# Attention heads stored raw in device memory and divided in transposed form, with a reordered gate and last stage

### Which function is being tuned?

```
x = x + attn(layernorm(x))     # softmax(q k^T * scale + pos_bias) v, 16 heads of 16, then Wout
x = x + xattn(layernorm(x))    # 16 heads of 64 over 64 context tokens, w_out, b_out
y = layernorm(x)
gates = softmax(y @ gate_w + gate_b); keep each token's top 2 of 8 experts
route = masked / (sum over batch + eps); each expert takes the top 512 positions of each batch
x = x + scatter_add(gelu(y[ids] @ W1[e] + b1[e]) @ W2[e] + b2[e])
```

### Which lines change?

The heads of a unit are copied reversed to `o_sb` by VectorE alone and stored from SyncE's queue, with their sums, in a tensor of device memory. ScalarE's copies, TensorE's turns, and the division of each unit are gone. In steps 5 to 7 SyncE loads the sums back, VectorE inverts them, and SyncE stores the inverses and loads them spread over the 16 rows of each head; the raw heads are loaded in transposed form into `lnT`, where GpSimd and VectorE multiply them by the inverses. The last head of each batch goes through memory after the loop. The projection is split by halves of its inner dimension. The gate logits of the last four tiles are computed from turned raw rows and scaled afterwards, the digit constants are made earlier, and the last normalisation's output moves to GpSimd. The selection is made in two halves. The masks of quarter 0 are products of TensorE as before; those of quarters 2, 1 and 3 are spread by DMA. The last product takes four tiles at a time in the first three quarters, and the products that kept TensorE busy ahead of the masks are left out.

```diff
+        plan = [("wo", 0), ("wo", 1), ("norm2", 0)] + [("wo", n) for n in range(2, 7)] + [("norm2T", 0), ("wo", 7), ("norm2", 1)]
...
-        plan += [("norm3", 3), ("gates", 0), ("norm3T", 3), ("gl", 3)]
+        plan += [("raw", 14), ("gl", 12), ("gl", 13), ("norm3", 3), ("raw", 15), ("gates", 0), ("gl", 14), ("gl", 15), ("gateT", 0)]
...
@@ -447,6 +469,54 @@
                 v = bass.AP(tensor=d_bound.tensor, offset=head * TOK + (u % 2) * S, ap=[[TOK, 1], [1, S]])
                 sp.dma_start(st_q[SHIFT_ROW:STACK, u, :], v).then_inc(stack_in[u], 16)
 
+            def store_heads(padded_head, b, o, done):
+
+                v = bass.AP(tensor=d_ho.tensor, offset=padded_head * (2 * DH * TOK) + b * S,
+                            ap=[[D, 4], [TOK, 2 * DH], [1, D]])
+                sp.dma_start(v, o_sb[:, o, :]).then_inc(done, 16)
+
+            def store_unit(it, u):
+
+                sp.wait_ge(heads_out, it * UNITS + u + 2)
+                store_heads(it * 2 + (u + 1) // 2, (u + 1) % 2, (u + 1) % 2, heads_stored[(u + 1) % 2])
+
+            def all_stored(unit):
+
+                for o in range(2):
+                    sp.wait_ge(heads_stored[o], 16 * (2 + (unit + o) // 2))
+
+            def load_raw(k, dst, chunk, rows, cols, done):
+
+                head = 1 + chunk * (H // CC) + rows.start // DH
+                v = bass.AP(tensor=d_ho.tensor, offset=(head * 2 + k) * DH * TOK + cols.start,
+                            ap=[[2 * DH * TOK, (rows.stop - rows.start) // DH], [TOK, DH], [1, cols.stop - cols.start]])
+                sp.dma_start(dst[rows, chunk, cols], v).then_inc(done, 16)
+
+            def load_sums(dst, head, n, width, done):
...
+            def spread_inverses(src, head, n, done, stored):
+
+                sp.wait_ge(inverted, stored)
+                v = bass.AP(tensor=d_inv.tensor, offset=head * TOK, ap=[[src.shape[1], src.shape[0]], [1, src.shape[1]]])
+                sp.dma_start(v, src).then_inc(inv_stored, 16)
+                sp.wait_ge(inv_stored, 16 * stored)
+                row = head % (H // CC) * DH
+                v = bass.AP(tensor=d_inv.tensor, offset=head * TOK, ap=[[TOK, n], [0, DH], [1, TOK]])
+                sp.dma_start(sums_T[row:row + n * DH, head // (H // CC), :], v).then_inc(done, 16)
+
+            def last_unit(b, done, stored):
+
+                sp.wait_ge(inverted, stored)
+                v = bass.AP(tensor=d_rec.tensor, offset=b * (2 * DH * S), ap=[[D, 4], [S, 2 * DH], [1, D]])
+                sp.dma_start(v, inv_unit[:, b, :]).then_inc(inv_stored, 16)
+                load_raw(0, lnT[:, :, :], 1, slice(P - DH, P), slice(b * S, (b + 1) * S), done)
+                sp.wait_ge(inv_stored, 16 * stored)
+                sp.dma_start(sums_T[P - DH:P, 1, b * S:(b + 1) * S], d_rec[b, DH:2 * DH, :]).then_inc(done, 16)
...
                     load_slab(eslab[:, u // 2, :], d_eline, u // 2, 0, ESLAB, eslab_in[u // 2])
-            with sp.Fori(0, STEPS - 1) as it:
+            def attention(it):
                 for u in range(UNITS):
                     if u % 2 == 1:
 
@@ -468,6 +538,36 @@
                         load_slab(eslab[:, u // 2, :], d_eline, it * 2 + 2 + u // 2, 0, ESLAB, eslab_in[u // 2])
                     sp.wait_ge(qk_done, it * TILES + TPB * (u + 1))
                     load_stack(it * 2 + 2 + u // 2, u)
+                    store_unit(it, u)
+
+            for o in range(2):
+                sp.sem_inc(heads_stored[o], 16)
+            with sp.Fori(0, STEPS - 3) as it:
+                attention(it)
+            all_stored(H - 1)
+            load_sums(sums_a, 0, H // 2, P, sums_in[0])
+            load_raw(0, lnT[:, :, :], 0, slice(0, P), slice(0, TOK), chunk_in)
+            attention(STEPS - 3)
+            spread_inverses(sums_a, 0, H // 2, chunk_in, 1)
+            attention(STEPS - 2)
+            store_unit(STEPS - 1, 0)
+            all_stored(2 * (H - 2) - 1)
+            load_sums(sums_b[0:96, :], H // 2, H // 2 - 2, P, sums_in[1])
+            load_raw(0, lnT[:, :, :], 1, slice(0, 96), slice(0, TOK), first_in)
+            store_unit(STEPS - 1, 1)
+            spread_inverses(sums_b[0:96, :], H // 2, H // 2 - 2, first_in, 2)
+            store_unit(STEPS - 1, 2)
+            all_stored(2 * (H - 1) - 1)
+            load_sums(sums_c, H - 2, 1, DH, sums_in[2])
+            load_raw(0, lnT[:, :, :], 1, slice(96, 112), slice(0, TOK), first_in)
+            store_unit(STEPS - 1, 3)
+            spread_inverses(sums_c, H - 2, 1, first_in, 3)
+            all_stored(2 * H - 2)
+            last_unit(0, first_in, 4)
+            sp.wait_ge(heads_out, STEPS * UNITS + 2)
+            store_heads(H, 1, 1, heads_stored[1])
+            all_stored(2 * H - 1)
+            last_unit(1, second_in, 5)
 
             sp.wait_ge(general_known, 1)
             with sp.If(sp.value_load(general[0:1, 0:1], min_val=0, max_val=1) > 0):
...
+                sp.dma_start(d_sel[:, cols], sel_b[0:P:8, cols]).then_inc(sel_out, 16)
+                sp.wait_ge(sel_out, 16 * (hf + 1))
+                for n in range(2 - hf, 4, 2):
+                    spread_flags(sp, n, 0)
+            for i, t in enumerate(out_order):
...
             for u in range(UNITS - 1):
                 stage(u // 2, u).then_inc(v_staged, 1)
 
-            def attention(it, last=False):
+            def scale(chunk, g):
+
+                cols = slice(g * 512, (g + 1) * 512)
+                pool.tensor_tensor(lnT[:, chunk, cols], lnT[:, chunk, cols], sums_T[:, chunk, cols], ALU.mult).then_inc(pool_scaled, 1)
+
+            def attention(it, last=False, scales=False):
...
-            with pool.Fori(0, STEPS - 1) as it:
+                    if scales and k % 2 == 1:
+                        pool.wait_ge(chunk_in, 32)
+                        scale(0, u)
+
+            with pool.Fori(0, STEPS - 2) as it:
                 attention(it)
...
+            i_ = ln_order.index(("norm3", 3))
+            after(pool, "norm3T", (1, 1))
+            for i in range(4):
+                pool.tensor_scalar(xn[:, i_ % 2, i, :], xt[:, 12 + i, :], mv[:, i, 0:1], ln_s[:, 2, i:i + 1],
+                                   ALU.subtract, ALU.mult).then_inc(ln_done if i == 3 else ln_tile, 1)
...
-            pool.tensor_scalar(equal, rr, r_s[:, 1:2], None, ALU.is_equal).then_inc(equal_done, 1)
+            for hf in range(2):
+                cols = slice(hf * 512, (hf + 1) * 512)
+                pool.tensor_scalar(equal[:, cols], rr[:, cols], r_s[:, 1:2], None, ALU.is_equal).then_inc(equal_done, 1)
...
-            def heads(o):
-                return act.activation(o_sb[:, o, :], ps[:, 6 + o, 0:D][:, ::-1], ACT.Copy).then_inc(heads_out, 1)
-
...
-                        u = g // TPB
-                        act.wait_ge(pv_done, it * TILES + TPB * (u + 1))
-                        heads((u - 1) % 2)
-            act.wait_ge(pv_done, (STEPS * UNITS + 1) * TPB)
...
-            def turn(wait, o):
-
-                pe.wait_ge(heads_out if o else dve_heads, wait)
-                for t in range(2):
-                    last = pe.transpose(ps[:, 6 + o, D + t * P:D + (t + 1) * P], o_sb[:, o, t * P:(t + 1) * P], ident[:, :])
-                last.then_inc(turned, 1)
-
...
                     weighted(it, i)
-                    if i % TPB == TURN_AT:
-                        turn(it * (UNITS // 2) + (i // SPAN + 1), (i // TPB + 1) % 2)
...
-            def project(b_, n):
-
-                for i in range(2):
-                    for c in range(CC):
-                        last = pe.matmul(b_[:, i * D:(i + 1) * D], lnT[:, c, (2 * n + i) * P:(2 * n + i + 1) * P],
-                                         woT[:, c, :], start=(c == 0), stop=(c == CC - 1), skip_group_check=True)
-                return last
-
-            pe.wait_ge(finished, STEPS * UNITS + 1)
-            end(turn_heads(job(pe, "oT", (0, 0)), 0, 0))
-            turn(STEPS * (UNITS // 2) + 1, 1)
-            for k, c in FIRST_TURNS[1:]:
-                end(turn_heads(job(pe, "oT", (k, c)), k, c))
+            def scaled(k):
+
...
+                    for c in range(CC):
+                        last = pe.matmul(b_[:, 0:E], ones[:, :], gw_sb[:, c, 0:E], start=(c == 0), stop=(c == CC - 1))
+                    end(last)
+                elif kind == "raw":
...
-            def second(t):
-
-                b_ = job(pe, "w2", t)
+            def second(tiles, ready):
+
+                banks = [job(pe, "w2", t) for t in tiles]
                 for m in range(NM):
-                    pe.matmul(b_[:, 0:D], hid[:, m, t * P:(t + 1) * P], w2[:, m, :], start=(m == 0), stop=False)
-                end(pe.matmul(b_[:, 0:D], sel_b[:, (t % TPB) * P:(t % TPB + 1) * P], b2p[:, t // TPB, :],
-                              start=False, stop=True))
+                    ready(m)
+                    for t, b_ in zip(tiles, banks):
+                        pe.matmul(b_[:, 0:D], hid[:, m, t * P:(t + 1) * P], w2[:, m, :], start=(m == 0), stop=False)
```

(146 more changed lines are left out.)

294 lines of the change are left out of this document (172 added, 122 removed).

### What did one profiled run look like?

The page is one execution under the profiler, slowest core; times in us unless marked ns, Lnnn a source line. Parts: engine busy times, 40 slices in busy tenths (PEclk is TensorE's granted clock), DMA queues, the critical chain, the costliest instruction groups (busy, mean ns, idle before and its releaser), DMA issues.

```text
span 594.9 us, 15144 instructions
## 1 busy us (share of the span) xinstructions
PE 562.0 (94%) x5584; PEld 331.1 (56%) x5584; DVE 455.0 (76%) x838; ACT 356.0 (60%) x454; POOL 266.3 (45%) x194
## 2 busy tenths in 40 slices
PE   8899998899999999999999999999999999978798
PEld 7784355444444444444444458457756778532486
DVE  3646623899999999999999977897897765678752
ACT  2543665999999999999999982233133332232000
POOL 3064662666666666666666646235145321000100
PEclk9799999999999999999999999999999999899999
DMA  9702555444444444444434201100000000000012
GB/s 239 237 11 85 184 171 174 133 150 145 147 143 146 147 146 145 147 145 146 142 129 137 86 2 43 35 1 0 0 2 2 0 1 1 2 0 1 10 62 72
DMA packets 30095, 53.06 MB, mean 89 GB/s; under 512 B 5900, under 2 KB 19004, under 8 KB 30060
## 3 DMA queue, kind: packets, MB, share of 16 engines
q1 hardware_dynamic: 28752, 52.36, 27.8%
q10 hardware_dynamic: 1308, 0.25, 0.4%
HBM read 43.88 MB, written 8.72 MB: 88 GB/s over the span
## 4 chain that ended last, share of the span: by engine, by line
PE 38%; SPq 27%; issue 15%; DVE 10%; DMA 6%; ACT 2%; POOL 2%; POOLq 1%; DVEq 0%; ACTq 0%
SPq L443 23%; PE ps L1110 6%; PE ps L1122 6%; PE ps L949 5%; PE ps L1164 5%; PE ps L974 4%; PE ps L992 3%; DMA side<-d_bound 3%; DMA big<-in_L_xattn_w_v_dram 2%; PE ps L1039 2%; DVE ring L1313 2%; SPq L453 2%; PE ps L835 1%; SPq L448 1%; PE ps L931 1%
## 5 line engine op out<-in xcount | busy, mean ns | idle before, releaser
L1313 DVE TENSOR_TENSOR ring<-ps,side 128x1024 f32<-128x1024 f32 x192 | 226.4, 1216 | 29.6 <-PE ps L974 27.4
L770 ACT ACTIVATE ring<-ring 128x1024 f32<-128x1024 f32 x192 | 192.5, 1056 | 4.5 <-DVE ring L1313 3.6
L580 POOL TENSOR_TENSOR ring<-ring,xn_f 128x1024 f32<-128x1024 f32 x64 | 153.5, 2399 | 89.4 <-ACT ring L765 89.4
L974 PE MATMUL ps<-side 97*32 97x512 bf16 x2048 | 139.7, 381 | 9.8 <-DMA side<-d_bound 5.0
L992 PE MATMUL ps<-ring,v_st 128*32 128x256 f32 x2048 | 133.3, 379 | 0.4 <-ACT ring L770 0.3
L992 PEld LDWEIGHTS ps<-ring,v_st 128*32 128x32 f32 x2048 | 61.5, 109 | 51.7 <-ACT ring L770 1.6
L974 PEld LDWEIGHTS ps<-side 97*32 97x32 bf16 x2048 | 47.2, 95 | 75.3 <-DVE ring L1313 15.7
L765 ACT ACTIVATE ring<-ps 128x1024 f32<-128x1024 f32 x64 | 64.8, 1013 | 2.8 <-PE ps L974 2.8
L637 POOL TENSOR_TENSOR ring<-ring,x_s 128x1024 f32<-128x1024 f32 x16 | 30.4, 1902 | 78.1 <-DVE x_s L1381 78.1
L804 ACT ACTIVATE ring<-ring 128x1024 f32<-128x1024 f32 x16 | 16.9, 1057 | 76.9 <-DVE ring L1409 76.9
L1122 PE MATMUL ps<-xvw,ring 128*128 128x256 f32 x256 | 57.9, 380 | 0.6 <-ACT ring L677 0.6
(11 more groups left out here) (205 smaller groups left out, 655.7 us busy)
## 6 DMA issues: line engine op xcount, KB each, us to landing
side<-d_line SPq DMA_DIRECT2D x16, 832.0 KB, 11.4
xn_f<-d_eline SPq DMA_DIRECT2D x16, 576.0 KB, 12.1
d_k<-side SPq DMA_DIRECT2D x8, 384.0 KB, 2.5
d_q<-ring SPq DMA_DIRECT2D x8, 384.0 KB, 2.6
side<-d_q SPq DMA_DIRECT2D x32, 96.0 KB
side<-d_k SPq DMA_DIRECT2D x32, 96.0 KB
xt<-in_x_dram SPq DMA_DIRECT2D x4, 512.0 KB, 12.7
side<-d_q SPq DMA_DIRECT2D x32, 64.0 KB
```

The source lines that it names most:

```text
L580: pool.tensor_tensor(r_, r_, eslab[:, u // 2, jt * P:jt * P + S], ALU.mult).then_inc(factor_done, 1)
L770: act.activation(r_, r_, ACT.Exp).then_inc(exp_done, 1)
L974: last = pe.matmul(ps[32 * c:32 * c + 32, 2 * slot_of[gi] + q, :], st_k[0:STACK, u, jt * P + 32 * c:jt * P + 32 * c + 32], st_q[0:STACK, u ...
L1313: dve.tensor_tensor(ring[:, g % TPB, :], ps[:, 2 * slot_of[g]:2 * slot_of[g] + 2, :].rearrange("p a b -> p (a b)"), slab[:, u // 2, at:at ...
```

### How long did it take before?

| what | value |
|---|---|
| measured time, median of 3 | 595.68 us (595.55 to 598.56) |
| profiled execution | 596.63 us, span 594.9 us |
| busy: TensorE, VectorE, ScalarE, GpSimd | 562.0, 455.0, 356.0, 266.3 us |
| TensorE's mean granted clock | 0.991 |
| bytes moved by DMA | 53.06 MB, 30095 packets |
| 120 to 340 us, inside the attention loop: TensorE, VectorE, ScalarE busy | 213.12, 209.13, 216.19 of 220 us |
| chain that ended last: SyncE's issue of the q and k stacks | 23% of the span |

### What happened to the run time?

New time over old: 1.0995, so slower.

The changed kernel takes 657.08 us (median of 4 runs, 651.84 to 659.73) against 596.95 us in the same runs. The ratio is 1.0995, 95% interval 1.091 to 1.1081: 60 us slower. The profiled execution took 659.73 us, its span is 658.0 us.

What follows compares the result with a forecast made beforehand. The prediction took SyncE's queue, as much as nearly full ScalarE, to set the attention loop's pace. It summed 595.7 + 30 (loop) - 18 (behind the loop) to about 607 us and predicted 605 us, range 573 to 618.

Steps and rivals of the forecast that it cites:

- SyncE's queue sets the loop's pace: Attention loop: SyncE issues stacks and slabs without a waiting gap, so whatever lengthens its queue lengthens the loop; about 30 us lost.
- a store costs the queue 0.6 us, 17 us for 28: Attention loop: 28 stores enter SyncE's queue ahead of the last stack, 0.6 us each with gaps, 17 us in all.
- loading back sums and raw heads and spreading inverses: Steps 5 and 6 of the loop: SyncE's queue also loads, waits for stored inverses and spreads them, about 13 us more.
- logits come 8 us sooner: Behind the loop: no turns of the heads, but two trips through memory for the last head, 8 us less.
- gate, selection and end: Behind the loop: gate saves about 4 us, selection in halves 3.5 us, fewer mask products and waits at the end 2.5 us.
- ScalarE's relief: Attention loop: copies taken from ScalarE, 0.37 us at two to a step, buy nothing while the queue sets the pace.
- The rival: Queue has hidden slack: stores cost nothing, ScalarE's 16 copies give 4 us, 18 us behind the loop stand; 573 us; faster 0.38.

### Why the prediction had the side right and the size wrong

The main cause: the raw heads go to memory and back through SyncE's one queue, which already issued stacks and slabs for the attention loop without a break (no gap above 0.8 us from 120 to 332 us in the trace of before). The loop's last product came 52.5 us later (405.7 for 353.2 us), out of 63.1 us by which the span grew. With the stores moved to GpSimd's queue, on top of four buffers for them, the kernel took 646.7 us where four buffers alone took 665.4 us; with the reload of the first eight heads left out of the loop it took 636.1 us where the whole change takes 657.1 us; with both, 615.4 us. Of the 69.1 us by which the whole change stands above a kernel with only its changes behind the loop (588.0 us), the two together take back 41.7 us; the other 27.5 us, most of them still in the loop, were not taken apart, and their cause stays open.

- **That SyncE's queue sets the loop's pace, so that whatever lengthens it lengthens the loop: held.** The row read for it was slight, a weight load of TensorE that waited 0.73 us for the last stack; the runs show it better. In the changed kernel's trace the pace seemed set by something else, VectorE's 12 waits of 29.0 us in all for stores to land. Four buffers in place of two took those waits away, yet the kernel took 665.4 us: the queue then issued without a break and TensorE waited for its stacks. Both are the same queue, once as the time a store needs to land behind slabs (9.4 us), once as the time until the next stack is issued.
- **That a store costs the queue 0.6 us, 17 us for 28 (27 stand ahead of the last stack): failed, too small.** With VectorE's waits gone a step of four stores took 36.7 us against 31.5 us, which is 1.3 us for each; with the stores issued on GpSimd's queue 0.9 us of these went. The issue itself took 0.67 us, not the 0.37 us of the store it was compared with, and the three loads of q behind it took 3.3 us where about 2.1 us is usual. An issue time was read as the price of a transfer, in a queue that already held its issuer back: before the change three loads of k took 6.1 us to issue behind two slabs of the bias and 2.4 us elsewhere.
- **That loading back sums and raw heads and spreading inverses costs about 13 us, an estimate from no row: failed, too small.** Leaving it out gave back 20.9 us, 17.9 us of it in the loop. SyncE stood still for 7 us until stored inverses had landed, and 1 MB of raw heads and 1 MB of spread inverses went ahead of later stacks and slabs. GpSimd's wait of 19.8 us for them, the longest single one inside the loop, was only where it surfaced: with its products moved one step on, VectorE waited 17.7 us for a slab and the time stayed, 664.9 us.
- **That logits come 8 us sooner after the loop: failed, wrong side.** They came 11.3 us later, and the cross-attention behind them, for which no change was forecast, took another 9.6 us more. The two trips for the last head were counted, but not what stood in front of them: a store that waited 12 us behind 768 KB of spread inverses, with TensorE idle for 11.2 us. A kernel with only the changes behind the loop left this stretch at 21.5 us and the cross-attention at 132.3 us, so both losses come with the heads' way through memory or with the order of the projection that goes with it. Of the 9.6 us, 7.0 us lie between the first logits and the first product of the output, where VectorE was busy 24.6 us for 16.7 us; no run isolates them.
- **That gate, selection and end gain 4, 3.5 and 2.5 us: held.** They gained 4.4, 4.1 and 1.8 us, and a kernel with only these changes took 587.95 us against 597.96 us.
- **That ScalarE's relief buys nothing while the queue sets the pace: not contradicted.** In no run were the steps as a whole shorter than the 31.3 to 31.8 us of before; with the stores off the queue four steps in the middle took 32.4 to 33.4 us, and single steps of 30.7 and 31.0 us stood beside longer ones. No run takes only the copies from ScalarE. (The rival counted 4 us for 16 copies; at 0.37 us they are 5.9 us.)
- **Not foreseen:** SyncE's sign that the two buffers are free came behind its first loads, and held the first copy up for 8.6 us. With the sign given earlier, and four buffers, the copy came 9 us sooner, but the loop had lost that again by its end.

The rival, that the queue had slack and the time would be 573 us, is out: with four buffers, where no store was waited for, the queue had no gap left and the kernel took 665.4 us. In sum, the loop lost 52.5 us where 30 us were forecast, and everything behind it lost 10.6 us (20.9 us up to the end of the cross-attention, less the 10.3 us gained after it) where a gain of 18 us was forecast.

The Trainium skill, "DMA: Bandwidth & Descriptors", section "Queues, rings and completion order", says that SyncE's and ScalarE's sequencers each own one row of rings on the same 16 DMA engines, taken in ring order on each engine. The traces agree: a 128 KB store of heads issued behind slabs and stacks landed after 9.4 us, a 128 KB store of inverses behind the loop, with nothing large ahead of it, after 3.5 us. The section "Rules for kernel authors" of the same page says that spreading transfers over issuing engines does not add bandwidth and only saves the sequencer's issue time. The runs agree for the larger part: with the stores on GpSimd's queue a step took 32.9 us in place of 36.7 us, and four issues of 0.67 us are 2.7 us of these 3.8 us; the last 1.4 us of a step over before stayed.

### What carries over to other kernels?

Before adding transfers, look whether the queue that will issue them ever pauses: one that issues without gaps can be as much a bound as a full engine, and a transfer in it can cost more than its own issue (1.3 us for 0.67 us here). A wait for a transfer's landing inside such a queue holds up everything behind it (7 us at a time here), and the engine that shows the longest wait need not be the cause: here VectorE's waits for stores (29.0 us) and GpSimd's wait for inverses (19.8 us) were removed and the time did not fall. When a change bundles parts, run the parts that do not touch the bound alone; here those parts alone made the kernel 10 us faster.

### What did the hardware show that was not expected?

A 128 KB store of heads landed 9.4 us after its issue on SyncE's queue, if it stood behind two slabs of the bias; on GpSimd's queue 17 such stores, not sorted by what went ahead, took 5.4 us in the median, and 6.8 us with the reload left out as well. A store of inverses of 8 KB with little ahead of it took 2.5 us.

The clock fell too: after TensorE had stood for 17.3 us, a group of 16 score products (L1099) that takes 1.04 us at the granted clock of 1.00 took 1.93 us, about the ratio of the levels 2.4 and 1.2 GHz. In the changed kernel's trace, TensorE in order of time:

```profile
355.48 1.08 PE L1117 MATMUL ps<-ring,v_st 128*32 128x256 f32 x8 [17.28 <-POOL ring L697]
356.33 1.93 PE L1099 MATMUL ps<-side 97*32 97x512 bf16 x16
358.04 1.93 PE L1117 MATMUL ps<-ring,v_st 128*32 128x256 f32 x16
359.75 1.35 PE L1099 MATMUL ps<-side 97*32 97x512 bf16 x16
360.92 1.04 PE L1117 MATMUL ps<-ring,v_st 128*32 128x256 f32 x16
361.78 1.04 PE L1099 MATMUL ps<-side 97*32 97x512 bf16 x16
```

The granted clock was 0.50 from 355.4 to 359.7 us, the level of 1.2 GHz, and 1.00 from 362 to 366 us. Over the whole span its mean was 0.942 against 0.991 before. The lower clock does not make the longer steps of the loop: with four buffers the granted clock was 1.00 over four steps that took 36.4 to 36.8 us each.
